# Kept positions looked up by rank with a least difference, and the top-16 of the next tile begun a block earlier

## What was changed

The lookup no longer compares: for the kept positions a difference to the begin of each row, and then to each column, is taken, and the least difference as an unsigned number gives the table row; two rounds of a subtraction and a minimum over 8 x 16 x 16 elements stand in place of four rounds of a comparison, a product and a sum over 2 x 16 x 53. The first tile's top-16 is begun between the token sums of the head and ends in block 0, and blocks 0 to 2 make tiles 1 to 3; block 3 makes none. `LATE` becomes 7, and the share of ScalarE in the rectified tiles becomes one pattern per block (189 of 256 tiles in a pair, 212 before).

```diff
 SLOTS = 4
-LATE = TU + 1
+LATE = TU - 1
...
-ACT_LATER = (2, 2) + (STEPS - 2) // 2 * (4, 3)
+ACT_LATER = [(4, 4, 4, 4) + (STEPS - 4) // 2 * (3, 4), (2, 2) + (STEPS - 2) * (3,), (2, 2) + (STEPS - 2) * (3,),
+             (2, 2) + (STEPS - 2) // 2 * (3, 2)]
...
-KEYS_AT = {2: 1, 3: 2, 4: 1, 5: 2, 6: 2, 7: 2, 8: 2, 9: 2, 10: 2, 11: 1}
-KEYS_EXP, KEYS_TURN = 10, 12
-KEYS_AT_FIRST = {4: 2, 5: 2, 6: 2, 7: 2, 8: 2, 9: 1}
-KEYS_EXP_FIRST, KEYS_TURN_FIRST = 8, 10
+HEAD_AT = {0: 2, 1: 2, 2: 2, 3: 2, 4: 1}
+HEAD_EXP, HEAD_TURN = 4, 5
+KEYS_AT_FIRST = {6: 2, 7: 2, 8: 2, 9: 2, 10: 2, 11: 2, 12: 1}
+KEYS_EXP_FIRST, KEYS_TURN_FIRST = 12, 13
+KEYS_AT = {2: 1, 3: 1, 4: 1, 5: 1, 6: 1, 7: 2, 8: 2, 9: 2, 10: 1, 11: 1}
+KEYS_EXP, KEYS_TURN = 11, 12
...
-    c[:, C_IOTA:C_IOTA + CAND] = np.arange(CAND)
-    c[:, C_HOFF:C_END] = np.repeat(np.arange(H) * NK * NK, TOP)
+    begins = [o for i0, n, m in TIES for o in range(sum(n_ * m_ for i_, n_, m_ in TIES if i_ < i0),
+                                                    sum(n_ * m_ for i_, n_, m_ in TIES if i_ <= i0), m)]
+    c[:, C_ROW:C_ROW + TOP] = np.array(begins) * NK * NK
+    c[:, C_COL:C_COL + TOP] = np.arange(TOP) * NK * NK
+    c[:, C_HOFF:C_END] = np.repeat(np.arange(H) * NK * NK, TOP) + NK * NK - 1
...
         sim = e_keys[0:HT, 0:2 * H * NK]
+        sim_1 = pt[:, :, :].rearrange("p a n -> p (a n)")[:, 0:2 * H * NK]
         cs = e_keys[0:HT, 1024:1024 + H * CAND].rearrange("p (h c) -> p h c", h=H)
-        cc = psum[0:HT, 6, 0:H * CAND].rearrange("p (h c) -> p h c", h=H)
-        at_cand = psum[0:HT, 6, H * CAND:H * CAND + CAND]
+        rows = psum[0:HT, 6, 0:H * TOP].rearrange("p (h a) -> p h a", h=H)
+        cols = psum[0:HT, 6, H * TOP:2 * H * TOP].rearrange("p (h b) -> p h b", h=H)
         at_eq = sb("at_eq", [P, 2 * H * P])
         at = at_eq[:, :].rearrange("p (a n) -> p a n", n=P)
         v1 = at_eq[:, 0:H * C].rearrange("p (h w) -> p h w", w=C)
-        eq = at_eq[0:HT, 0:2 * TOP * CAND]
+        below = at_eq[0:HT, 0:H * TOP * TOP].rearrange("p (h m a) -> p h m a", h=H, m=TOP)
...
+        def head_at(p, k, near, far):
+            return (4 * (p - 1) + (not far), int(not far)) if near and k == 0 else None
         def list_at(p, k, near, far):
-            if not near or (k == BLOCKS - 1 and not far):
-                return None
-            t = k if far else k + 1
-            return 4 * (p - 1) + t, t, t > 0
-        def act_tiles(near):
-            return ACT_LATER if near else ACT_FIRST
+            t = k + 1
+            return (4 * (p - 1) + t, t, t > 1) if near and (far or k) and t < 4 else None
+        def act_tiles(k, near):
+            return ACT_LATER[k] if near else ACT_FIRST
...
+            def sims_0(p):
+                act.wait_ge(s["topk_done"], 4 * (p - 1) + 1)
+                act.wait_ge(s["av_ready"], BLOCKS * p + 1)
+                copy_sims(4 * (p - 1))
+            def sims_1(p, far):
+                if far:
+                    act.wait_ge(s["y_read"], 4 * (p - 1) - 1)
+                copy_sims(4 * (p - 1) + 1, (1, 2), sim_1)
+            def tok(p, sims):
                 act.wait_ge(s["tok_z"], p + 1)
                 nc.scalar.activation(zt, zt, ACT.Tanh).then_inc(s["tok_tanh"], 1)
+                if sims:
+                    sims_0(p)
                 act.wait_ge(s["tok_sub"], p + 1)
                 nc.scalar.activation(sc[:, :, :], sc[:, :, :], ACT.Exp).then_inc(s["tok_exp"], 1)
+                if sims:
+                    sims_1(p, True)
...
+            def sims_0(p, far):
+                pe.wait_ge(s["xm_ready"], p)
+                if far:
+                    pe.wait_ge(s["idx_ready"], 4 * (p - 1))
+                    pe.wait_ge(s["y_read"], 4 * (p - 1) - 1)
+                pe.wait_ge(s["at_read"], 16 * p + 1)
+                sims(0)
+            def sims_1(p):
+                pe.wait_ge(s["exps_done"], BLOCKS * p + 1)
+                sims(1, (1, 2))
...
                 weights_of(unit)
-                for _ in islice(steps, 2):
+                for _ in islice(steps, 3):
...
+                next(steps, None)
...
-                cn.link(V.tensor_copy(code[:, 0, :, :], ti[:, 0, :, :]))
-                hoff = con[0:HT, C_HOFF:C_END].rearrange("p (h m) -> p h m", h=H)
-                cn.link(V.scalar_tensor_tensor(out=code[:, 1, :, :], in0=ti[:, 1, :, :], scalar=float(NK),
-                                               in1=hoff, op0=ALU.mult, op1=ALU.add))
-                def pairs_of(dst, src):
-                    o = 0
-                    for i0, ni, nj in TIES:
-                        cn.link(V.tensor_tensor(
-                            dst[:, :, o:o + ni * nj].rearrange("p h (i j) -> p h i j", i=ni),
-                            src[:, 0, :, i0:i0 + ni].unsqueeze(3).to_broadcast([HT, H, ni, nj]),
-                            src[:, 1, :, 0:nj].unsqueeze(2).to_broadcast([HT, H, ni, nj]), ALU.add))
-                        o += ni * nj
-                pairs_of(cs, tv)
-                yield
-                cn.wait()
-                pairs_of(cc, code)
-                cn.link(V.tensor_copy(at_cand, con[0:HT, C_IOTA:C_IOTA + CAND]))
+                o = 0
+                for i0, ni, nj in TIES:
+                    cn.link(V.tensor_tensor(
+                        cs[:, :, o:o + ni * nj].rearrange("p h (i j) -> p h i j", i=ni),
+                        tv[:, 0, :, i0:i0 + ni].unsqueeze(3).to_broadcast([HT, H, ni, nj]),
+                        tv[:, 1, :, 0:nj].unsqueeze(2).to_broadcast([HT, H, ni, nj]), ALU.add))
+                    o += ni * nj
                 yield
                 cn.hold()
                 yield from top16([(cs[:, h, :], fv[:, h, :], fi[:, h, :]) for h in range(H)])
                 V.tensor_tensor(ff[:, :, :], fv[:, :, :], fv[:, :, 0:1].to_broadcast([HT, H, TOP]), ALU.subtract)\
                     .then_inc(s["fin_sub"], 1)
-                cn.link(V.tensor_copy(keyf[:, :, :], fi[:, :, :]))
-                eq3 = eq.rearrange("p (a c) -> p a c", c=CAND)
-                eq4 = eq.rearrange("p (h m c) -> p h m c", h=2, c=CAND)
-                for hg in range(H // 2):
+                cn.link(V.tensor_scalar(keyf[:, :, :], fi[:, :, :], float(NK * NK), float(NK * NK - 1), ALU.mult, ALU.add))
+                for dst, src, per, at0 in ((rows, ti[:, 0, :, :], 1.0, C_ROW), (cols, ti[:, 1, :, :], float(NK), C_COL)):
+                    cn.link(V.scalar_tensor_tensor(
+                        out=dst, in0=src, scalar=per, op0=ALU.mult, op1=ALU.add,
+                        in1=con[0:HT, at0:at0 + TOP].unsqueeze(1).to_broadcast([HT, H, TOP])))
+                for table in (rows, cols):
                     yield
                     cn.wait()
-                    kf = keyf[:, 2 * hg:2 * hg + 2, :].rearrange("p h m -> p (h m)")
-                    cn.step(V.tensor_tensor(eq3, kf.unsqueeze(2).to_broadcast([HT, 2 * TOP, CAND]),
-                                            at_cand.unsqueeze(1).to_broadcast([HT, 2 * TOP, CAND]), ALU.is_equal))
-                    cn.step(V.tensor_tensor(eq4, eq4, cc[:, 2 * hg:2 * hg + 2, :].unsqueeze(2)
-                                            .to_broadcast([HT, 2, TOP, CAND]), ALU.mult))
-                    cn.link(V.tensor_reduce(kf, eq3, AX.X, ALU.add))
+                    cn.step(V.tensor_tensor(below, keyf[:, :, :].unsqueeze(3).to_broadcast([HT, H, TOP, TOP]),
+                                            table.unsqueeze(2).to_broadcast([HT, H, TOP, TOP]), ALU.subtract))
+                    cn.link(V.tensor_reduce(keyf[:, :, :].bitcast(U32), below.bitcast(U32), AX.X, ALU.min))
+                cn.wait()
+                cn.link(V.scalar_tensor_tensor(
+                    out=keyf[:, :, :], in0=keyf[:, :, :], scalar=-1.0, op0=ALU.mult, op1=ALU.add,
+                    in1=con[0:HT, C_HOFF:C_END].rearrange("p (h m) -> p h m", h=H)))
...
+                    if head:
+                        if j <= HEAD_TURN:
+                            for _ in islice(steps, HEAD_AT.get(j, 0) if j < HEAD_TURN else None):
+                                pass
+                        if j == HEAD_TURN + 1:
+                            keys_turned(*head)
...
+                        at_keys, at_turn = (KEYS_AT, KEYS_TURN) if fresh else (KEYS_AT_FIRST, KEYS_TURN_FIRST)
+                        if j == min(at_keys):
+                            steps = topk(q, sim if fresh else sim_1)
+                        if min(at_keys) <= j <= at_turn:
+                            for _ in islice(steps, at_keys.get(j, 0) if j < at_turn else None):
...
+                    steps = topk(4 * (p - 1), sim)
                     if not far:
                         for _ in steps:
                             pass
                         keys_turned(4 * (p - 1), 0)
+                        steps = topk(4 * (p - 1) + 1, sim_1)
```

More of the change, by code:

```diff
@@ L90 @@
 C_BATCH = C_ROWS + 2 * BLOCKS
-C_IOTA = C_BATCH + 2
-C_HOFF = C_IOTA + CAND
+C_ROW = C_BATCH + 2
+C_COL = C_ROW + TOP
+C_HOFF = C_COL + TOP
```

(98 more changed lines are left out.)

43 lines of the change are left out of this document (19 added, 24 removed).

## The program it belongs to

```python
h = tok(x)                          # windows of 9 tokens, tanh scores, softmax, weighted sum: (16, 248, 64)
h = h + attn(layernorm(h))          # 8 heads, score = -sum_w |q - k| / 8, softmax over source tokens and one zero
h = h + ffn(layernorm(h))
# ffn, per token and head: product keys
sim = einsum('pbnhd,pkhd->pbnhk', q, pk_keys)         # two lists of 64
scores, idx = top_k(sim, 16)                          # of each list
score = scores[0][..., :, None] + scores[1][..., None, :]   # 256 pairs
index = idx[0][..., :, None] + 64 * idx[1][..., None, :]
final_scores, pk_idx = top_k(score, 16)
final_indices = take_along_axis(index, pk_idx)
w = softmax(final_scores)
k = sum_k w * keys_table[final_indices + 4096 * head]       # 128 gathered rows per token
v = sum_k w * values_table[final_indices + 4096 * head]
out = causal_attention(x @ Wq / 8, k, v) @ Wo
```

## The kernel as it stood

| what | value |
|---|---|
| median of 3 runs | 5583.09 us (5574.23 to 5584.63) |
| the profiled execution: time / span | 5581.72 / 5579.9 us |
| busy: TensorE, VectorE, ScalarE, GpSimd | 3688.0, 3205.2, 3330.8, 3777.9 us |
| mean granted TensorE clock | 0.798 |
| first wait of GpSimd for indices (before the first gather) | 451.3 us |
| GpSimd's waits for slots, 700 to 1100 us | 56.6 us |
| last exponential of the attention starts at | 4746.9 us |

### Profiler output for the unedited kernel

The page is one execution under the profiler, slowest core; times in us unless marked ns, Lnnn a source line. Parts: engine busy times, 40 slices in busy tenths (PEclk is TensorE's granted clock), DMA queues, the critical chain, the costliest instruction groups (busy, mean ns, idle before and its releaser), DMA issues.

```text
span 5579.9 us, 121575 instructions
## 1 busy us (share of the span) xinstructions
PE 3688.0 (66%) x49160; PEld 2414.4 (43%) x49160; DVE 3205.2 (57%) x9976; ACT 3330.8 (60%) x2902; POOL 3777.9 (68%) x3977
## 2 busy tenths in 40 slices
PE   5974777677766777677766777677767777323223
PEld 3553444444443444444444444444444444222213
DVE  5667663556656666556656666556655666334421
ACT  3654878487757777477747777477757777000000
POOL 0005776667777777777777777777777777777774
PEclk8986888788878888788878888788878888555555
DMA  1001111111121111211121111211121111111111
GB/s 28 2 11 36 54 54 44 51 45 53 55 63 53 54 54 55 62 55 54 54 62 54 54 54 55 62 54 54 54 63 54 54 54 55 53 54 53 53 53 36
DMA packets 141698, 282.13 MB, mean 51 GB/s; under 512 B 71952, under 2 KB 73104, under 8 KB 141104
## 3 DMA queue, kind: packets, MB, share of 16 engines
q0 software_dynamic: 127216, 260.96, 16.5%
q1 hardware_dynamic: 10880, 11.42, 0.7%
q10 hardware_dynamic: 3008, 1.61, 0.2%
HBM read 272.71 MB, written 1.02 MB: 49 GB/s over the span
## 4 chain that ended last, share of the span: by engine, by line
POOL 45%; issue 18%; PE 16%; ACT 11%; DVE 9%; DMA 1%; ACTq 0%; POOLq 0%; DVEq 0%; PEldq 0%
POOL g_rows L400 45%; ACT ring L452 10%; PE psum L652 8%; DVE at_eq L1028 1%; DVE at_eq L1026 1%; PE psum L739 1%; PE psum L744 1%; PE psum L659 1%; DVE code L1030 1%; PE psum L525 1%; DVE ring L1093 1%; PE psum L633 1%; PE psum L749 1%; DMA g_rows<-in_tables,idx 0%; PE psum L612 0%
## 5 line engine op out<-in xcount | busy, mean ns | idle before, releaser
L400 POOL DMA_INDIRECT g_rows<-in_tables,idx x3968 | 3773.8, 951 | 1748.8 <-issue 1202.3
L452 ACT ACTIVATE ring<-qp,nx1t 128x1984 f32<-128x1984 f32 x1580 | 2932.5, 1941 | 240.4 <-PE psum L652 144.1
L652 PE MATMUL psum<-ring,wpat 128*32 128x248 f32 x32768 | 2143.6, 422 | 813.9 <-ACT ring L452 556.6
L652 PEld LDWEIGHTS psum<-ring,wpat 128*32 128x32 f32 x32768 | 1136.1, 123 | 1721.2 <-ACT ring L452 602.0
L1093 DVE TENSOR_SCALAR ring<-qp,x1t 128x1984 f32<-128x1984 f32 x468 | 882.6, 1918 | 61.8 <-PE psum L652 52.3
L525 PE MATMUL psum<-g_rows,wz 128*32 128x128 f32 x7936 | 330.9, 312 | 650.6 <-DMA g_rows<-in_tables,idx 592.7
L440 ACT ACTIVATE sm<-psum,small 124x124 f32<-124x124 f32 (+1 forms) x256 | 103.9, 411 | 1017.5 <-DVE small L1057 999.9
L859 DVE COPY acc<-psum 128x128 f32<-128x128 f32 (+1 forms) x256 | 73.7, 288 | 960.7 <-PE psum L525 937.0
L525 PEld LDWEIGHTS psum<-g_rows,wz 128*32 128x32 f32 x7936 | 269.2, 125 | 715.2 <-issue 622.9
L866 DVE COPY kvt<-psum 128x128 f32<-128x128 f32 (+1 forms) x256 | 72.6, 283 | 616.4 <-PE psum L534 596.9
L982 DVE FIND_INDEX8 ti<-tv,e_keys 124x8 uint32<-124x64 f32 (+1 forms) x1536 | 295.5, 215 | 0.0
(11 more groups left out here) (171 smaller groups left out, 3591.6 us busy)
## 6 DMA issues: line engine op xcount, KB each, us to landing
g_rows<-in_tables,idx POOLq DMA_INDIRECT x3968
ring<-in_x SPq DMA_DIRECT2D x32, 279.0 KB
ring<-in_xT SPq DMA_DIRECT2D x8, 128.0 KB
out_h<-outb SPq DMA_DIRECT2D x32, 31.0 KB
g_rows<-in_wpkT POOLq DMA_DIRECT2D x2, 128.0 KB, 6.4
wqh<-in_wqvT ACTq DMA_DIRECT2D x2, 128.0 KB, 8.1
wvf<-in_wqvT ACTq DMA_DIRECT2D x2, 128.0 KB, 7.7
wqo<-in_wqT POOLq DMA_DIRECT2D x2, 128.0 KB, 7.4
```

The costliest lines, as they stand in the source:

```text
L400: nc.gpsimd.indirect_dma_start(g_rows[:, u % SLOTS, i, :], None, tables, bass.IndirectOffsetOnAxis(idx[:, t, at_tok:at_tok + 1], 0))\
L452: ins = nc.scalar.activation(d[:, j % RING, g, :].rearrange("p (h a b) -> p h a b", h=H, a=QA), qp[:, :, :, :].rearrange("p a h b -> p h a ...
L652: ins = mm(s_of(h, slice(32 * g, 32 * g + 32)), wpat[:, h, 15 - j:47 - j], d[:, j % RING, g, h * NW:h * NW + NW], start=(j == 0 and h % 2 ...
```

## Timing with the edit

The kernel now needs 1.7% less time.

The changed kernel takes 5485.24 us (median of 4 runs, 5483.54 to 5488.44) against 5581.61 us (4 runs) in the same comparison: a ratio of 0.983, 95% interval 0.9813 to 0.9847. It is 1.7% faster. The profiled execution has a span of 5482.9 us, before 5579.9 us: 97.0 us less.

A forecast was written before the change was run, and what follows sets the result against it. The prediction took GpSimd's gather queue as the bound, about 4977 us without waits. From 5583 us it took 15 for the earlier first gather and 70 for waits, and added 7 for the drain: 5505 us, range 5475 to 5545.

The forecast's parts named there:

- the first step of the prediction: GpSimd's gather queue, not the engines the change relieves, sets the end: 3968 gathers need about 4977 us without a wait.
- The earlier first gather: Before the first gather: the first tile's serial lookup gives 14 us, dropped small passes 1 us more; 15 us off.
- The waits: Gather queue after its first gather, nearly all before 1600 us: about 70 of 95 us of index and slot waits go.
- the next pair's first indices come about five steps sooner: Hand-over to the next pair: one of two reasons given for about 70 of 95 us of waits to go.
- More units are consumed in the second iteration: Second iteration: the other reason given for about 70 of 95 us of index and slot waits to go.
- What was said to be off the path: VectorE's 14 us saved per tile, some 440 us, and 23 ScalarE tiles per pair moved to VectorE: almost none on path.
- The strongest way to slower: At each pair, two fewer units left over (40 us) run the queue dry; six gaps give about 5740 us; slower: 0.05.
- The drain: After the last gather: last unit weighed four steps earlier, two more head pairs of the causal tile, about 7 us more.

## Looking back

### Why the prediction was right

**The main cause.** GpSimd's queue of gathers, at about 1.254 us each, sets the end, and in the changed kernel it runs from its first gather to its last without a stop. Most of the gain falls at one place: the second pair's first indices are written 97.1 us sooner (1164.3 to 1067.2 us), and so the queue starts that pair's first gather 92.5 us sooner (1165.5 to 1073.0 us). The other 4.5 of the 97.0 us are what is left of 13.3 us of short waits in the later pairs, which go, after somewhat longer gathers and issue gaps and a longer stretch behind the last one. That the queue rules was the first step of the prediction, and it was right. VectorE and ScalarE time saved in the later pairs brings no more than these few us: the loop took 624.6 us per pair before, from the third on, and the queue needs 622.0 us for its 496 gathers, so the two were nearly even. With each subtraction of the changed kernel's lookup done four times (584.9 us of them in place of 145.7) the queue did not wait once behind 1200 us for more than 0.3 us; of the 57.4 us by which that run's span is longer (5540.3 against 5482.9 us), 49.5 us lie ahead of the second pair's first gather (1122.5 against 1073.0 us), and most of the rest is the gathers, busy for 3781.5 in place of 3774.8 us.

**The earlier first gather.** The prediction took off 15 us for the first tile's lookup, which stands serially before the first gather. The size was right: the first gather started at 445.5 us in place of 460.0. The passes were estimated at 2.32 us and took 2.28 to 2.29. The Trainium skill, page "VectorE: DVE Perf Modes", section on the TRN2 errata, gives 2291 ns for an fp32 `tensor_tensor` add of 2048 elements; the subtraction's 2276 ns here agree. But it is a gain only because the queue, once started, is not stopped again: with the lookup put alone into the kernel before, the first gather started at 442.6 us and 63.1 us of waits remained.

**The waits.** The prediction expected about 70 of the 95 us behind the first gather to go; all 95.2 us went. This is the term that was mis-sized, and the larger part of the difference between the 5505 us predicted and the 5485 us measured. Against it stand 7.8 us that the sum did not have: the gathers and the gaps between them took longer, 6.7 us of it gaps that had been counted inside waits. Of its two reasons, "the next pair's first indices come about five steps sooner" holds: a step takes some 8.5 us (a block of 16 took 135.5), and the indices follow the end of the second iteration by 93.0 us in place of 136.2. "More units are consumed in the second iteration" was given for the slot waits to go, and the changed kernel does not need it: with nine units left over again, and so 23 instead of 25 weighed there, it takes 5478.6 us, and its slot waits are 0.9 us. With the old shares and a lookup made as dear as the old one (each subtraction four times) the two units do count: seven left over in place of nine cut the slot waits between 600 and 1200 us from 65.6 to 29.4 us, but 29.4 us of waits for indices came in their place. What made the slots suffice stays open; the length of the second iteration alone does not decide it, for with the lookup put alone into the kernel before it ended at 991.6 us and 39.7 us of slot waits remained, and with the new schedule and a lookup as dear as the old one it ended at 1018.3 us and 1.5 us remained.

**What was said to be off the path.** Of the 14 us of VectorE per tile and the 23 tiles per pair moved to it the prediction said that almost none is on the path, and it counted only the first tile's lookup. Taking back the lookup's saving or the shares one at a time, that holds from the third pair on. In the second iteration it does not: it ends at 974.2 us in place of 1028.1, but at 1018.3 us with the lookup made as dear as the old one and at 1009.3 us with the old shares, and these two kernels take 54 and 26 us longer than the changed one.

**What shortened the start.** The indices come 97.1 us sooner because the second iteration ends 53.9 us sooner (974.2 in place of 1028.1 us) and they follow its end 43.2 us more closely. Neither the lookup nor the new schedule alone is the cause, and they are not simply additive in every mix. The lookup alone brings 48 us (5536.2 us against 5584.3); the new schedule with a lookup as dear as the old one brings 45 us (5539.5 us); together they bring 96. The lookup alone shortens the second iteration (it ends at 991.6 us) and hardly the distance from there to the indices (133.5 us); the new schedule with the dear lookup shortens the distance (103.0 us) more than the iteration (1018.3 us). The mean granted TensorE clock from 450 to 900 us was 0.83 of full speed before, 0.89 after, 0.87 with the lookup alone and 0.84 with the dear lookup; whether it shortened the second iteration too, or only follows from the denser work, no run shows. Within the schedule the parts depend on each other. With the cheap lookup but the old shares the kernel takes 5511.1 us, still 25 us less than with the lookup alone. With both the dear lookup and the old shares, so that only the new plan of the steps at which the lists are made and, in one of two kernels, the seven units stay, it is slower than before: 5620.1 us with seven units left over (ratio 1.0039) and 5636.7 us with nine (ratio 1.0098). With nine, blocks 1 and 2 take 150.2 and 145.8 us and block 3, which makes no list, 133.6 us. The pairs take 636.2 us each with nine and 637.7 with seven, longer than the queue's 622.0 us, so that the loop sets the end, and the queue shows it as waits for slots with nine and for indices with seven. Part of this loss may come from the dear lookup itself, which costs what the old one did but makes ten passes in two rounds in place of twelve in four: with nine units, in block 1 of the third pair, they ran in one stretch and ScalarE paused there for 14.5 us, against 7.7 us in the kernel before. So it is not shown that the new plan would lose as much with the old lookup.

**The strongest way to slower** was said to be a queue that runs dry at each pair. In the changed kernel it did not happen: from the third pair on the indices are written some 9 to 10 us before the queue takes them up. That VectorE had been relieved, as the prediction thought, is not the whole reason, since with the dear lookup and the new shares VectorE was busier than in the kernel before (3531.1 against 3205.2 us), and the queue did not run dry at these pairs either. With the dear lookup, the old shares and seven units it does happen: 68.4 us in five waits between 1700 and 4400 us, some 14 us each and not 40.

**The drain.** About 7 us more were expected behind the last gather; 4.9 us were measured (54.5 against 49.6 us), and with nine units left over it is 50.4 us.

### What to carry to other kernels

When one engine issues a fixed number of equal pieces and the program's end follows its last one, add up only three things: when it starts, how long it waits, and what stands behind its last piece; and ask of each wait what it is there for, because two waits in a row on one queue can be one delay seen twice. A saving that brings the start forward is lost again if the next hand-over does not move with it. A part of a schedule can lose by itself and win beside others; here a kernel in which VectorE was busy for less than before (3181.7 against 3205.2 us) took 1% longer, so look at where in a block the work lies, and not only at its sum.

### What the runs showed of the hardware that was not expected

VectorE's rectifying pass over 128x1984 takes two quite different times. In the changed kernel, first up to 440 us, then from there on (durations min/median/max in ns, first and last start):

```profile
L1134 DVE TENSOR_SCALAR ring<-qp,x1t x160: 1242/1248/1255, 71.2 to 375.3; 128x1984 f32<-128x1984 f32 x160
```

```profile
L1134 DVE TENSOR_SCALAR ring<-qp,x1t x469: 2250/2269/2281, 510.9 to 4658.6; 128x1984 f32<-128x1984 f32 x157
```

All 160 passes of the first pair are short and all later ones long. Two things change in between: the access pattern, by which the first pair's passes read permuted and write in order and the later ones read in order and write permuted, and that gathers run from 445.5 us on. The traces speak against the gathers. In the run with the dear lookup the queue stood still from 1086.9 to 1122.5 us, and a pass within that time was as long as the others:

```profile
1118.10 2.28 DVE L1135 TENSOR_SCALAR ring<-qp,x1t 128x1984 f32<-128x1984 f32 x1 [0.33 <-DVE ff L1080]
```

In the kernel before two passes at 1147.5 and 1157.8 us, in the pause of the queue up to 1165.5 us, took 2.27 and 2.28 us. That leaves the access pattern, which no run changed by itself. For the shares it means that the 161 tiles handed from ScalarE to VectorE cost it 1246.1 - 882.6 = 363.5 us, 2.26 us each, and not the 1.94 us that they cost ScalarE nor the 1.92 us of the mean over all pairs.

The changed kernel has little slack at the second pair: the indices' write starts at 1067.2 us and the queue takes them up at 1073.0 us, 5.8 us later, where a queue that stood waiting went on after 1.2 us in the kernel before. In the run with nine units left over they were written 14 us sooner (1053.4 us), and the end came only 7.5 us sooner by the spans (5475.4 against 5482.9 us). Of these, 4.1 us are the shorter stretch behind the last gather and 2.6 us the first gather, which started at 442.9 in place of 445.5 us: the 14 us themselves brought nothing, for the queue's own pace had become the limit.
